# Layer norms and channel sums of a fused vision tower, moved from channel-major to token-major

### What is the reference?

```python
t = unfold3x3(x)                                   # [tokens, 9*64]
h = (t * sigmoid(relu(t @ W1 + b1) @ W2 + b2)) @ W3 + b3
h = concat([cls_tok, h])                           # 3137 tokens of 64 channels
hn = layernorm(h)                                  # over the 64 channels
u = w_norm1 * rmsnorm(hn)
q, k, v = split(u @ w_qkv); q = elu(q) + 1; k = elu(k) + 1
a = linear_attention(q, k, v) @ w_out + b_out      # 8 heads of 8
h2 = hn + a
h = h + h2 + w_norm2 * rmsnorm(h2)
y = layernorm(h)                                   # over the 64 channels
out = h + sum_of_top2(gate_e * expert_e(y))        # 6 experts of three 64x64 layers
```

### What does the change do?

The chunk's centred value is transposed once into tokens (112 x 512) and kept there in a ring. Squares, sums, factors, the second residual and both norms behind it are then computed on tokens, with the factor broadcast along 64 channels by the access pattern. Two transposes back to channels remain (`u_tok`, `y_tok`). Sets of transposes go from nine to five, of those that belong to norms from seven to three. The second centring product gives way to a sum on VectorE and an addition on GpSimd. The attention's output product is taken with the activations as weights, so that it lands on tokens. The final sum is split: the expert output is added to `h` in channels, and the block's own output is added after the last transpose, on VectorE, where ScalarE copied before. Three of the six gate multiplications go from VectorE to GpSimd. `x` is laid out by quarters on the host, so that tile k is contiguous. `q_prod` stands beside `w2(., 4)`; the fixed orders of all engines are new, and stages lie up to two steps further apart.

```diff
-            def var_mean_a(r):
-                pe.wait_ge(sqa_set, r + 1)
-                to_tokens(L1, sq_a, a_size(r)).then_inc(vara_done, 1)
-
-            def spread_u(r):
...
+            def tokens_a(r):
+                pe.wait_ge(xca_set, r + 1)
+                pass
+                to_tokens(L1, xc_a, a_size(r)).then_inc(xt_done, 1)
+
+            def channels_u(r):
...
+                to_channels(L1, u_tok, a_size(r)).then_inc(ut_done, 1)
...
-            def spread_hn(r):
...
-                to_channels(L1, rx_h, a_size(r)).then_inc(rxh_done, 1)
...
+                for k in range(nt):
+                    for img in range(2):
+                        mm = pe.matmul(ps[0:tw, O[img], k * C:(k + 1) * C], src[half(img), k * tw:(k + 1) * tw],
+                                       cst("wo")[half(img)], start=True, stop=True)
...
-            def mean_sq_b(t):
...
-                to_tokens(F6, sq_b, b_size(t)).then_inc(ms_done, 1)
-
-            def spread_b(t):
...
-                to_channels(F6, rx_b, b_size(t)).then_inc(rxb_done, 1)
-
-            def center_b(t):
...
-                for img in range(2):
-                    pe.matmul(ps[half(img), F6, 0:nt * tw], cst("center")[half(img)], h3[t % 3][half(img), 0:nt * tw],
-                              start=True, stop=True).then_inc(ctrb_done, 1)
-
-            def var_mean_b(t):
-                pe.wait_ge(sqc_set, t)
-                to_tokens(F6, sq_c, b_size(t)).then_inc(varb_done, 1)
...
+            def channels_y(t):
...
+                to_channels(F6, y_tok, b_size(t)).then_inc(yt_done, 1)
...
+            for step in range(13, 57):
+                expert_h2(step - 11, 2); kv_prod(step - 2); expert_h1(step - 10, 0); w2(step - 1, 2)
+                expert_out(step - 11, 0); w3(step - 1, 0); expert_h1(step - 10, 1); w2(step - 1, 3); w3(step - 1, 1)
+                kv_outer(step - 2); expert_out(step - 11, 1); q_prod(step - 2); w2(step - 1, 4)
+                expert_out(step - 11, 2); w3(step - 1, 2); w3(step - 1, 3); expert_h2(step - 10, 0); w3(step - 1, 4)
+                gates_channels(step - 10); attention(step - 8); w1(step, 0); w1(step, 1); w1(step, 2); w1(step, 3)
+                att_channels(step - 8); center_a(step - 1); w1(step, 4); expert_h2(step - 10, 1)
+                channels_y(step - 9); tokens_a(step - 1); out_proj(step - 8); w2(step, 0); router(step - 9)
+                expert_h1(step - 10, 2); logits(step - 9); w2(step, 1); expert_bias(step - 10)
+                out_tokens(step - 12); channels_u(step - 1)
...
+            def normed_hn(t):
...
+                pool.tensor_tensor(groups(hn_b, tw, g), groups(xt_of(t, CLS_T), tw, g),
+                                   per_group(rstd_of(t, CLS_T), tw, g), ALU.mult).then_inc(hn_set, 1)
...
+            for step in range(10, 57):
+                rstd_u_(step); gate_hidden(step - 9, 0); weighted_h2(step - 7); rms_b_(step - 7)
+                gate_hidden(step - 9, 2); gate_hidden(step - 9, 4); block_v(step - 7); block_w(step - 7)
+                centered(step - 7); rstd_b_(step - 7); rstd_h_(step - 1); normed_hn(step - 6); biased_hn(step - 6)
...
-            def spread_copy(dst, src, nt, tw, done):
-
-                dve.tensor_copy(dst[0:tw, 0:nt * P].rearrange("p (g c) -> p g c", c=C),
-                                src[0:tw, 0:2 * nt].unsqueeze(2).to_broadcast([tw, 2 * nt, C])).then_inc(done, 1)
+            def sum_channels(dst, src, nt, tw, done):
+
+                dve.tensor_reduce(dst[0:tw, 0:2 * nt], groups(src, tw, 2 * nt), AX_X, ALU.add).then_inc(done, 1)
...
+                dve.tensor_tensor(groups(u_tok, tw, g), groups(xt_of(r, 0), tw, g), per_group(rstd_u, tw, g),
+                                  ALU.mult).then_inc(utok_set, 1)
...
+                dve.tensor_tensor(out_t[g % 2][0:tw, 0:nt * P].rearrange("p (m k c) -> p m k c", m=2, c=C),
+                                  by_token(v_b[g % V_SLOTS][0:tw, 0:nt * P]), by_token(ps[0:tw, D0, 0:nt * P]),
+                                  ALU.add).then_inc(outt_set, 1)
```

More of the change, by code:

```diff
@@ L195, in build, with sems @@
[L195 to L201, removed]
+        def sems(names):
+            return [sem(n) for n in names.split()]
@@ L214, in as_rows, with by_tile @@
-        def as_rows(ap):
-            return ap.rearrange("p (r c) -> p r c", c=W)
+            if unit < 6:
+                rows = x_tile[s % 2][:, XC_AT[img]:XC_AT[img] + XC_W].rearrange("p (k r) -> p k r", k=NT)
+                return rows[:, :, m * QW:m * QW + TILE]
+            at = XP_AT if unit == UNITS - 1 else XR_AT[img]
+            return by_tile(x_tile[s % 2][:, at:at + XR_W])
+        def by_tile(ap):
+            return ap.rearrange("p (k c) -> p k c", c=TILE)
         def bank(b, n=N, p0=0, p1=P):
@@ L299, in _ @@
             load_pack(2)
[L300 to L311, removed]
+            for step in range(4, 12):
+                load_x(step - 1)
+            load_x(11); save_gates(1); spread_gates(1); load_x(12); save_gates(2); spread_gates(2)
+            for step in range(14, 58):
+                load_x(step - 1); save_gates(step - 11); spread_gates(step - 11); store_out(step - 13)
+            for step in range(58, 69):
+                save_gates(step - 11); spread_gates(step - 11); store_out(step - 13)
+            store_out(56); store_out(57)
             sp.wait_ge(out_stored[0], 16 * (CLS_T // 2))
@@ L371, in w3 @@
             def w3(s, m):
+                if m == 0:
+                    pe.wait_ge(h1_set, s)
                 if m < 4:
@@ L821, in _ @@
-            expert_out(56, 0); expert_out(56, 1); expert_out(56, 2); expert_h2(57, 0); gates_channels(57)
-            out_tokens(56); expert_bias(57); expert_h2(57, 1); expert_h2(57, 2); expert_out(57, 0)
-            expert_out(57, 1); expert_out(57, 2); out_tokens(57)
+            w1(1, 0); w1(1, 1); w1(1, 2); w1(1, 3); center_a(0); w1(1, 4); tokens_a(0); w2(1, 0); w2(1, 1)
+            channels_u(0)
+            for step in range(2, 9):
+                kv_prod(step - 2); w2(step - 1, 2); w3(step - 1, 0); w2(step - 1, 3); w3(step - 1, 1)
+                kv_outer(step - 2); q_prod(step - 2); w2(step - 1, 4); w3(step - 1, 2); w3(step - 1, 3)
+                w3(step - 1, 4); w1(step, 0); w1(step, 1); w1(step, 2); w1(step, 3); center_a(step - 1); w1(step, 4)
+                tokens_a(step - 1); w2(step, 0); w2(step, 1); channels_u(step - 1)
@@ new lines, in _ @@
+            kv_prod(56); expert_h1(48, 0); expert_out(47, 0); expert_h1(48, 1); kv_outer(56); expert_out(47, 1)
+            q_prod(56); expert_out(47, 2); expert_h2(48, 0); gates_channels(48); attention(50); att_channels(50)
+            expert_h2(48, 1); channels_y(49); out_proj(50); router(49); expert_h1(48, 2); logits(49)
+            expert_bias(48); out_tokens(46)
+            for step in range(59, 65):
+                expert_h2(step - 11, 2); expert_h1(step - 10, 0); expert_out(step - 11, 0); expert_h1(step - 10, 1)
+                expert_out(step - 11, 1); expert_out(step - 11, 2); expert_h2(step - 10, 0)
+                gates_channels(step - 10); attention(step - 8); att_channels(step - 8); expert_h2(step - 10, 1)
+                channels_y(step - 9); out_proj(step - 8); router(step - 9); expert_h1(step - 10, 2)
+                logits(step - 9); expert_bias(step - 10); out_tokens(step - 12)
@@ L1065, in _ @@
-            relu2(57, 0); out_copy(56); relu2(57, 1); relu1(57, 4); relu1(57, 5); relu2(57, 2); relu2(57, 3)
-            relu2(57, 4); relu2(57, 5); out_copy(57)
+            xc_copy(0); hidden(1); square_a(0); xt_copy(0); gate_tanh(1, 0); gate_tanh(1, 1)
+            for step in range(3, 10):
+                gate_tanh(step - 2, 2); gate_tanh(step - 2, 3); u_copy(step - 3); exp_k(step - 3, 0)
+                copy_v(step - 3, 0); exp_k(step - 3, 1); copy_v(step - 3, 1); gate_tanh(step - 2, 4)
+                gate_tanh(step - 2, 5); gate_tanh(step - 2, 6); gate_tanh(step - 2, 7); gate_tanh(step - 2, 8)
+                exp_q(step - 3); unfold_out(step - 2); xc_copy(step - 2); hidden(step - 1); square_a(step - 2)
+                xt_copy(step - 2); gate_tanh(step - 1, 0); gate_tanh(step - 1, 1)
@@ new lines, in _ @@
+            gates_copy(1); relu2(1, 0); square_c(2); relu2(1, 1); att_copy(3); xc_copy(10); hidden(11); relu2(1, 2)
+            relu2(1, 3); y_copy(2); square_a(10); xt_copy(10); gate_tanh(11, 0); router_relu(2); gate_tanh(11, 1)
+            relu1(1, 4); square_b(3)
+            for step in range(13, 58):
+                relu1(step - 12, 5); gate_tanh(step - 2, 2); gate_tanh(step - 2, 3); u_copy(step - 3)
+                relu2(step - 12, 4); relu2(step - 12, 5); exp_k(step - 3, 0); copy_v(step - 3, 0)
+                relu1(step - 11, 0); exp_k(step - 3, 1); gate_exp(step - 11); relu1(step - 11, 1)
+                copy_v(step - 3, 1); gate_tanh(step - 2, 4); gate_tanh(step - 2, 5); relu1(step - 11, 2)
```

(89 more changed lines are left out.)

1195 lines of the change are left out of this document (521 added, 674 removed).

### What does the profiler show before the change?

The page is one execution under the profiler, slowest core; times in us unless marked ns, Lnnn a source line. Parts: engine busy times, 40 slices in busy tenths (PEclk is TensorE's granted clock), DMA queues, the critical chain, the costliest instruction groups (busy, mean ns, idle before and its releaser), DMA issues.

```text
span 1933.0 us, 38307 instructions
## 1 busy us (share of the span) xinstructions
PE 1847.3 (96%) x13033; PEld 786.1 (41%) x13033; DVE 1293.6 (67%) x3687; ACT 1088.2 (56%) x2213; POOL 505.3 (26%) x346
## 2 busy tenths in 40 slices
PE   7899999999999999999999999999999999998886
PEld 2333344444444444443434443434444444444332
DVE  3456767576767767676767676767676767677763
ACT  3444556556565656556565565556565556554544
POOL 0112222222222222223232222222222222233320
PEclk9999999999999999999999999999999999999987
DMA  3121242424243333333333334242424242312433
GB/s 127 68 82 56 57 123 62 123 62 116 68 114 71 104 81 103 81 96 89 94 91 93 92 81 103 77 109 66 119 65 120 62 123 62 95 40 64 101 69 74
DMA packets 77186, 168.32 MB, mean 87 GB/s; under 512 B 6049, under 2 KB 62273, under 8 KB 76993
## 3 DMA queue, kind: packets, MB, share of 16 engines
q1 hardware_dynamic: 76992, 165.87, 32.9%
HBM read 151.80 MB, written 14.05 MB: 86 GB/s over the span
## 4 chain that ended last, share of the span: by engine, by line
issue 70%; POOL 20%; PE 5%; DVE 2%; DMA 2%; ACT 1%; POOLq 0%; SPq 0%; DVEq 0%; ACTq 0%
POOL rstd_h L1072 4%; POOL rms_b L1072 4%; POOL rstd_b L1072 4%; POOL sum_b L1094 3%; POOL h L1110 3%; PE ps L713 1%; DMA gate_sp<-gates_d 1%; POOL rstd_u L1072 1%; PE ps L674 1%; PE ps L694 1%; DVE gh L1469 1%; PE ps L398 0%; PE ps L334 0%; DMA x_tile<-x_rows 0%; DMA gates_d<-gates_c 0%
## 5 line engine op out<-in xcount | busy, mean ns | idle before, releaser
L840 ACT ACTIVATE th<-ps,b_half 128x448 f32<-128x448 f32 x504 | 300.9, 632 | 221.3 <-PE ps L364 208.5
L1141 DVE SCALAR_TENSOR_TENSOR gated<-th,x_tile 128x448 f32<-128x448 f32 x504 | 312.1, 622 | 29.5 <-ACT th L840 14.5
L969 ACT ACTIVATE f<-ps,packed 128x448 f32<-128x448 f32 (+1 forms) x342 | 197.8, 633 | 186.3 <-PE ps L694 157.2
L959 ACT ACTIVATE f<-ps,packed 128x448 f32<-128x448 f32 (+1 forms) x342 | 197.6, 629 | 171.9 <-PE ps L674 171.8
L1469 DVE TENSOR_TENSOR gh<-f,gate_sp 128x448 f32<-128x448 f32 (+1 forms) x342 | 194.6, 615 | 128.0 <-DMA gate_sp<-gates_d 102.2
L364 PE MATMUL ps<-h,packed 64*128 64x448 f32 x896 | 229.0, 588 | 13.1 <-ACT th L840 6.2
L1072 POOL TENSOR_TENSOR rstd_u<-var_u,exponent 112x8 f32<-112x8 f32 (+1 forms) x57 | 92.4, 1621 | 401.2 <-DVE var_u L1167 401.2
L380 PE MATMUL ps<-gated,w_half 128*64 128x448 f32 x896 | 195.7, 553 | 1.2 <-DVE gated L1141 1.2
L334 PE MATMUL ps<-x_tile,packed 128*64 128x448 f32 x896 | 185.3, 550 | 9.1 <-DMA x_tile<-x_rows 7.1
L674 PE MATMUL ps<-y,packed 64*128 64x448 f32 (+1 forms) x684 | 174.7, 588 | 6.8 <-ACT f L959 4.9
L1094 POOL TENSOR_TENSOR sum_b<-ring,h 128x448 f32<-128x448 f32 x56 | 70.5, 1259 | 415.7 <-DVE h L1313 415.6
(11 more groups left out here) (140 smaller groups left out, 2995.9 us busy)
## 6 DMA issues: line engine op xcount, KB each, us to landing
gate_sp<-gates_d SPq DMA_DIRECT2D x112, 672.0 KB, 9.6
x_tile<-x_rows SPq DMA_DIRECT2D x56, 696.0 KB, 5.4
x_tile<-x_rows SPq DMA_DIRECT2D x56, 580.0 KB, 4.0
out<-out_t SPq DMA_DIRECT2D x56, 224.0 KB, 5.7
gates_d<-gates_c SPq DMA_DIRECT2D x56, 21.0 KB
packed<-pack SPq DMA_DIRECT2D x1, 682.0 KB, 9.3
packed<-pack SPq DMA_DIRECT2D x1, 448.0 KB, 5.9
packed<-pack SPq DMA_DIRECT2D x1, 366.0 KB, 3.0
```

Source lines behind the costliest of these rows:

```text
L840: act.activation(th[(u + s) % 4][:, :], bank(S0 + u % 2), ACT.Tanh, bias=b2_half[:, m:m + 1], scale=0.5).then_inc(th_set, 1)
L959: act.activation(f1[j % 4][:, 0:n], bank(L0 + j % 2, n), ACT.Relu, bias=cst("eb1")[:, j // 2:j // 2 + 1]).then_inc(f1_set, 1)
L969: act.activation(f2[j % 4][:, 0:n], bank(S0 + j % 2, n), ACT.Relu, bias=cst("eb2")[:, j:j + 1]).then_inc(f2_set, 1)
L1141: dve.scalar_tensor_tensor(as_rows(gated[u % 4][:, :]), as_rows(th[(u + s) % 4][:, :]), 1.0, x_view(s, u), ALU.add, ALU.mult).then_inc(gat ...
```

### How long did it take before?

| what | value |
|---|---|
| device time, median of 3 runs | 1931.33 us (1930.71 to 1935.79) |
| the profiled execution: span from first to last instruction | 1933.0 us |
| TensorE matmul busy | 1847.3 us, 96% of the span, 13033 instructions |
| VectorE busy | 1293.6 us, 67%, 3687 instructions |
| ScalarE busy | 1088.2 us, 56%, 2213 instructions |
| GpSimd busy | 505.3 us, 26%, 346 instructions |
| mean granted TensorE clock | 0.987 of full speed |
| DMA | 168.32 MB, mean 87 GB/s |

### Faster or slower?

Change in run time: +8.5%.

The changed kernel takes 2097.14 us (median of 4, 2091.6 to 2098.96), the kernel before 1932.32 us: a ratio of 1.0846, 95% interval 1.0826 to 1.0865. It is 8.5% slower. The profiled execution took 2098.96 us, its span is 2097.2 us.

The account below looks back on a forecast made before the run. The prediction took TensorE to bound the kernel: 1931 us, minus 175 for TensorE work, plus 45 for the VectorE-GpSimd loop, plus 30 for fill and drain, gave 1831 us. It predicted 1830 us, between 1765 and 1910.

Parts of the forecast that it names:

- TensorE's saving: Main loop: four transpose sets and the second centring product go, saving about 3.3 of 32.5 us a step, some 175 us.
- GpSimd's load: Main loop: nine wide GpSimd operations a step instead of two raise its work from 8.9 to 18 to 20 us.
- The loop through VectorE and GpSimd: Second RMS norm to first norm's factor: 27 to 31 us, near TensorE's 29, losing about 1 us a step, some 45.
- Fill and drain: Pipeline start and end: the deeper pipeline adds about 30 us, where that chain and not TensorE sets the pace.
- The way to a slower end: GpSimd operations slow beside VectorE, the loop takes 35 us a step, launch near 2010 us; slower had chance 0.13.

### Why was the prediction wrong?

The main cause is a collision of VectorE and GpSimd. The change gives GpSimd nine wide operations a step that read SBUF, and while one runs, a VectorE operation with both inputs in SBUF stands still until it ends; TensorE then waits for VectorE, 188 us in the 47 steps of the main loop. With the nine operations replaced by fills of the same width, which read nothing and leave their part of the result out, these waits are 4.7 us, and the changed kernel takes 1805.22 us (one execution) instead of 2097.14. So without the collision the change is 6.7% faster than the kernel before (1934.99 us beside it), and the collision, with the lower TensorE clock behind its waits, costs 292 us. The Trainium skill states the rule (SBUF — State Buffer, Who interferes with whom): a VectorE instruction with two SBUF inputs contends with a GpSimd instruction that reads SBUF, not with one that only writes. The traces agree: the pixel gate is at 759 ns with reading operations, at 616 with fills, and was at 622 before. The loss can be had without the change: with twelve reading additions a step put on GpSimd, the kernel before goes from 1934.99 to 2114.4 us. With fills of about the same total length it takes 1993.38 us (1933.62 beside it), and about half of those 60 us is one wait of TensorE, for a factor whose power came late behind the fills.

Point by point:

- **TensorE's saving, forecast as 3.3 us a step: right in kind, too small.** With fills, TensorE's busy time in 47 steps is 1312.95 us, against 1511.71 before, both at a granted clock of 1.00: 4.2 us a step, 199 us. Where the other 0.9 us a step came from was not split up.
- **GpSimd's load, forecast as 18 to 20 us a step: nearly right.** It is just below, 17.7 us (834.22 us in 47 steps).
- **The loop through VectorE and GpSimd, forecast as 27 to 31 us "by the same durations", near TensorE's 29 us, for a loss of 45 us: this is the step that failed.** I took the lengths of VectorE's operations over from the old trace, where GpSimd had two wide operations a step. Beside nine, they don't hold. From the mean lengths before and after (`u_tok` against the run with fills) the stretch is 69 us on the pixel gate (504 times 137 ns), 36 on `u_tok`, 53 on `gs_dif`, 46 on the second `g_e`, 39 on `g_m` and 17 on `g_d`: 260 us, 4.6 us a step. TensorE's idle time in the 47 steps grew by 169 us (189.6 against 20.3), where I had put 45, and 188 of the 189.6 are waits for VectorE. The step became 34.0 us where 28.1 was there to be had; with VectorE at its old lengths the loop did keep up with TensorE, as the run with fills shows.
- **TensorE's clock was not in the forecast.** After a long wait for `u_tok` the clock is granted at half, 1.2 GHz, and the next products run slow (the changed kernel; us, then busy time of TensorE, of its weight loads, of VectorE, ScalarE and GpSimd, then the granted clock):

```profile
1033.00:1035.00 2.00, 0.28 (x4) 0.05 (x1) 2.00 (x3) 0.30 (x1) 1.34 (x1) 1.00 0.00 0
1035.00:1037.00 2.00, 2.00 (x12) 0.89 (x12) 1.87 (x7) 0.54 (x1) 0.00 (x0) 0.50 0.29 75
```

  TensorE stood idle for 1.72 us and then worked at 0.50. In the 47 steps, the same products are busy 1409.44 us in the changed kernel and 1312.95 with fills: 96 us, of which the mean clock of 0.96 accounts for some 64 by my estimate (0.04 times 1599); the rest was not split up.
- **Fill and drain, forecast as 30 us: mis-sized.** They cost 97 us more than before (223 and 275 us against 196 and 205), and 83 us more in the run with fills as well, so this part is not the collision. It goes with stages that lie further apart, and in the drain the clock is at 0.70 against 0.89; no run changed the depth alone, so that is argued.

The span's balance: 199 us of TensorE work less in the 47 steps, 96 us more for the same products at a lower clock, 169 us more idle time there (189.6 against 20.3), 27 us more fill, 70 us more drain. From the unrounded rows that is 164 us more, and the two spans differ by 164.2.

The way to a slower end that I had named, with 13 in 100 and 2010 us, was close: I had GpSimd's operations slowing beside VectorE, a step of 35 us. The step was 34.0 us, and GpSimd did slow down: the wide addition into `v_b` took 1.62 us, another of the same width 1.04. But what TensorE waited for was VectorE standing still, which I had not named, and fill, drain and clock came on top; that the number came close was in part luck.

Moving the three expert gate products alone back to VectorE brings the changed kernel to 1959.22 us. Those three had been moved to relieve an engine that was 67% busy; each took 0.62 us there, and on GpSimd they cost the whole kernel 138 us more. Still missing to the kernel before are 26 us, while the six operations of the norms go on reading beside `u_tok` and `g_m`.

### What carries over to other kernels?

Before moving an elementwise operation to an idle GpSimd, list what VectorE will run beside it: in this kernel, operations with two SBUF inputs stopped until the reading GpSimd operation ended, even those with eight columns, and those with an operand in PSUM or one input mostly didn't. Count the loss by the length of the GpSimd operation, not by that of the VectorE one, and look whether TensorE waits behind it. The GpSimd operation stops as well when VectorE's has started first, so its length alone in the old trace is no forecast either. To test such a suspicion cheaply, replace the reading operation by fills of the same width that last about as long: the queue stays nearly as full, and the collision is gone.

### What did the runs show of the hardware that was not expected?

- The shortest operations lose most in proportion. `gs_dif`, 112 x 8, goes from 163 to 1085 ns. It lies within the recorded span of a power on GpSimd, yet with the same power beside it takes 165 ns when fills stand in place of the gate products, and 154 ns when these are back on VectorE. So the gate product behind the power stretches it; how that can happen inside the power's recorded span stays open, as GpSimd's recorded spans are rough.
- Fills are not wholly free. Beside them the small scalar operation `gs_r` (112 x 8, one input) took 498 ns in the changed kernel with fills, 193 in the kernel before; beside reading additions, the copy of a factor to 512 columns took 852 ns instead of 417. The Trainium skill (SBUF — State Buffer, Who interferes with whom) says that copies and scalar operations can enter modes that use the ports shared with GpSimd as well.
- The stop goes both ways. With GpSimd's wide operations cut to 64 columns, one of them that started 0.22 us behind a `u_tok` of VectorE took 0.74 us instead of 0.29 and ended 0.15 us after it.
- In the changed kernel a lower TensorE clock mostly followed the long waits. In 26 of the 47 steps of the changed kernel TensorE stood idle for 1.72 to 2.3 us in front of the transposes of `u_tok`, and in 25 of these the granted clock over the next 2 us was below 1.00 (0.50 to 0.93). In the other 21 steps this wait was 0 to 0.78 us, and the clock there was 1.00. With the three gate products back on VectorE, are 34.2 us in all instead of 61.1 and mostly 0.5 us each, and the loop's granted clock was 1.00.
